# Products with zeros in TensorE's idle time, in the last slots of a two-layer recurrence

**Profiler page.** One profiled execution on the slowest core, in us unless ns is written; L12 is line 12 of the kernel. 1 busy time (PEld: TensorE's weight loads), 2 busy tenths in 40 slices (PEclk: granted clock), 3 DMA queues, 4 the chain that ended last, 5 costly groups with the idle time before them and its releaser, 6 DMA issues.

```text
span 364.9 us, 23285 instructions; the slowest of 8 cores (358.7 to 364.9 us)
## 1 busy us (share of the span) xinstructions
PE 334.2 (92%) x9977; PEld 316.6 (87%) x9977; DVE 263.6 (72%) x1293; ACT 249.1 (68%) x1198; POOL 116.6 (32%) x330
## 2 busy tenths in 40 slices
PE   2577859999999999999999999999999999999974
PEld 0145649999999999999999999999999999999873
DVE  1686877998887867777777777777777777766643
ACT  5665654776677777777777777777777777766632
POOL 2001212333333333333333333333333333333311
PEclk9997666888888888888889999999999999996666
DMA  6993000000000001000000000101000000000000
GB/s 181 298 317 132 2 2 4 4 33 5 32 6 4 32 4 35 4 34 4 33 4 33 6 32 4 35 4 35 4 33 5 32 8 11 26 6 31 5 31 31
DMA packets 5431, 14.11 MB, mean 39 GB/s; under 512 B 720, under 2 KB 976, under 8 KB 5328
## 3 DMA queue, kind: packets, MB, share of 16 engines
q1 hardware_dynamic: 5328, 12.62, 10.7%
HBM read 8.43 MB, written 4.19 MB: 35 GB/s over the span
## 4 chain that ended last, share of the span: by engine, by line
PE 84%; DVE 8%; ACT 4%; issue 2%; DMA 1%; POOLq 0%; POOL 0%; ACTq 0%; DVEq 0%
PE acc L376 28%; PE acc L366 26%; PE acc L346 17%; PE acc L348 9%; PE acc L342 3%; DVE w_lo_in L744 1%; ACT squares L491 1%; DVE arg L800 1%; DVE z L787 1%; ACT h L564 1%; DVE x_peak_parts L656 1%; DMA small_in<-small 1%; PE gate L327 1%; DVE w_lo_rec L744 0%; ACT h_parts L569 0%
## 5 line engine op out<-in xcount | busy, mean ns | idle before, releaser
L787 DVE TENSOR_REDUCE z<-acc 128x32 f32<-128x64 f32 (+1 forms) x389 | 94.6, 244 | 76.8 <-PE acc L376 56.5
L346 PE MATMUL acc<-x_parts,w_hi_in 128*128 128x128 f16 (+1 forms) x768 | 127.9, 253 | 0.0
L348 PE MATMUL acc<-x_parts,w_lo_in 128*128 128x64 f16 (+1 forms) x768 | 117.7, 215 | 0.0
L366 PE MATMUL acc<-h_parts,w_in 128*128 128x16 f16 x2816 | 111.4, 170 | 4.8 <-ACT h_parts L598 3.5
L376 PE MATMUL acc<-h_parts,w_in 128*128 128x32 f16 x2816 | 107.7, 177 | 0.2
L938 POOL TENSOR_TENSOR x_leaked<-h,leak 128x64 f32<-128x64 f32 x127 | 42.5, 335 | 195.1 <-DVE h_parts L808 195.1
L366 PEld LDWEIGHTS acc<-h_parts,w_in 128*128 128x128 f16 x2816 | 94.5, 97 | 7.2 <-ACT h_parts L598 4.2
L376 PEld LDWEIGHTS acc<-h_parts,w_in 128*128 128x128 f16 x2816 | 90.1, 96 | 0.6 <-DVE h_parts L808 0.2
L346 PEld LDWEIGHTS acc<-x_parts,w_hi_in 128*128 128x128 f16 x768 | 76.1, 104 | 2.8
L348 PEld LDWEIGHTS acc<-x_parts,w_lo_in 128*128 128x128 f16 x768 | 76.1, 103 | 0.1
L558 ACT ACTIVATE gate<-z 128x32 f32<-128x32 f32 x256 | 51.0, 201 | 30.1 <-DVE z L787 13.9
(11 more groups left out here) (100 smaller groups left out, 273.4 us busy)
## 6 DMA issues: line engine op xcount, KB each, us to landing
out<-outs SPq DMA_DIRECT2D x15, 256.0 KB, 2.2
x_in<-x SPq DMA_DIRECT2D x5, 512.0 KB, 18.0
w_rec<-wh SPq DMA_DIRECT2D x4, 512.0 KB, 12.8
x_in<-x SPq DMA_DIRECT2D x6, 256.0 KB, 11.0
w_in<-wz SPq DMA_DIRECT2D x2, 512.0 KB, 5.9
w_in<-wx SPq DMA_DIRECT2D x2, 512.0 KB, 13.5
out<-outs SPq DMA_DIRECT2D x1, 192.0 KB, 1.9
out<-outs SPq DMA_DIRECT2D x1, 64.0 KB, 1.5
```

The lines of the kernel that those rows point to most:

```text
L346: nc.tensor.matmul(acc, w_hi[layer][W_IN][:, k, cols], x_parts[:, :, :, k, :], start=False, stop=False, skip_group_check=True)
L348: mm = nc.tensor.matmul(acc[:, 0], w_lo[layer][W_IN][:, k, cols], x_parts[:, 0, :, k, :], start=False, stop=False, skip_group_check=True)
L366: mm = nc.tensor.matmul(acc[:, 0, at, :], w_rec(layer, step, 1)[:, k, g * P:(g + 1) * P], h_parts[layer][:, k, 0, :], start=first and step ...
L787: nc.vector.tensor_reduce(z[layer][:, of(ks), :], acc(chunk), AXIS.X, ALU.add).then_inc(z_made[layer], 1)
```

**Old kernel.**

| what | value |
|---|---|
| time, median of 3 runs | 361.42 us (361.38 to 362.88) |
| span of the profiled execution, slowest core (core 2) | 364.9 us |
| spans of the eight cores in it | 358.7 (core 6) to 364.9 us; core 0: 363.5 us |
| mean granted TensorE clock, core 2, core 0, core 6 | 0.867, 0.879, 0.957 |
| TensorE busy | 334.2 us, 92% |
| VectorE, ScalarE, GpSimd busy | 263.6, 249.1, 116.6 us |
| the nine products with zeros of L460, core 2 | 421 / 437 / 587 ns (least, median, most), at 35 to 47 us |

**Computes.**

```python
# layer 0: h = cond; Wh, Wz are the halves of W
gate = sigmoid(h @ Wh.T + z_t @ Wz.T + b)
h = tanh(h * (1 - alpha) + gate * z_t)          # z = x (128 rows, 128 steps, 512 features)
x = x + hs
# layer 1: h = cond
h = tanh(x_t @ Wx + b + h @ Wh)
x = x + hs
```

**Patch.** From slot 120 on, products of 512 columns with zeros as both operands are put at the end of some slots, with a wait on sums that are then long read, into PSUM banks that hold nothing still wanted: two in slots 120, 121, 124 and 125, three in slots 128, 129, 132, 133 and 134, one in slots 130 and 131. Nobody reads their results.

```diff
+LATE_FILL = {120: 2, 121: 2, 124: 2, 125: 2, 128: 3, 129: 3, 130: 1, 131: 1, 132: 3, 133: 3, 134: 3}
...
                 input_products(lots[1])
                 for n in range(FILL[at] if at < len(FILL) else 0):
                     nc.tensor.matmul(acc1_bank[0][:, :], zeros[:, :P], zeros[:, :], start=True, stop=True)
+                if at in LATE_FILL:
+
+                    spare_bank = acc0_bank[0][0] if at < T else acc1_bank[0]
+                    if at < T:
+                        pe.wait_ge(z_made[0], nth(0, ALONE - 1))
+                    else:
+                        pe.wait_ge(z_made[1], nth(1, ALONE - 1))
+                    for n in range(LATE_FILL[at]):
+                        nc.tensor.matmul(spare_bank[:, :], zeros[:, :P], zeros[:, :], start=True, stop=True)
                 if at == TURN1:
```

**Outcome.** Change in run time: -0.68%.

The changed kernel took 359.69 us against 362.38 us before (medians of 22 runs each); the ratio is 0.9932, with a 95% interval of 0.9909 to 0.9955. That is 0.0068 x 362.38 = 2.5 us less. The ratio is that of the fast runs, without those that one die's lower clock made longer; the medians of all runs lie 2.7 us apart.

The account below looks back on a forecast made before the run. TensorE was taken to set the pace up to slot 119 and to be on the path in the later low-clock stretches; -3.8 + 0.6 + 0.4 = -2.8 us gave 358.6 us, taken as 358.9 us, range 357.0 to 362.0.

Parts of the forecast that it names:

- The step that half of the input pairs' time comes back: Slots 122 to 131: 48 input pairs take 0.08 us each instead of 0.16 us, 3.8 us gained on core 2.
- The step that took that core for all: Slots 122 to 131: core 2's 3.8 us, with nearly all pairs in low stretches, entered the kernel's sum.
- the 2.6 us that the prediction set beside the 3.8 us: Slots 122 to 131: about 2.6 us lost on a core with one low stretch fewer than core 2.
- The cost of the added products: Slots 120 to 125 cost 0.6 us, slots 130 and 131 0.4 us; the last eight slots' threes fit.
- The estimate of 0.22 us for one product: Added products of 512 columns: 0.22 us each at full clock, estimated from 437 ns at a low clock.
- The 0.3 us that the prediction kept back for a low stretch that stays on some core: After slot 120: 358.9 us taken instead of 358.6 us, since a low stretch may stay and the slowest core counts.
- The feared other side: Added products don't hold the clock, run at 0.44 us, overrun 6.2 us; about 364.5 us if half do; slower 0.15.

**Why the prediction was right in its time and not in two of its terms.**

**Main cause: the granted clock.** Before, it fell to 0.50, 1.2 GHz, on every core several times in the last 40 us, and of the 48 pairs of layer-1 input products (one of 128 and one of 64 columns, four pairs to a lot) in slots 122 to 131, between 24 and 45 on a core, 32 on average, started at that level. With the added products it is 1.00, 2.4 GHz, to the last product on all eight cores, and the stretch from slot 119's last lot to TensorE's end fell from a mean of 35.55 to 32.91 us. That is shown, not argued: with the same 25 products cut from 512 to 16 columns, the low stretches came back and the kernel took 363.0 us, the same as before (ratio 1.0014, interval 0.9985 to 1.0042), while the whole change gives 0.9932 (0.9909 to 0.9955). The Trainium skill ("TensorE: Matmul & The Clock Gate", "Part 1: The HAM clock gate") names these two levels, an idle and a busy one; the traces agree, with 0.50 and 1.00.

**The step that half of the input pairs' time comes back was right.** The prediction read 0.16 us per pair at the low clock and 0.08 us at the full one, 48 pairs, 3.8 us on the core with three low stretches. A pair now takes 0.08 us. On that core the tail fell from 36.38 to 32.92 us, 3.46 us, and with some 0.3 us of cost added back (below) 3.7 us. That isn't all from pairs: 43 of the 48 started at the low clock there, 43 x 0.08 = 3.4 us. Lots that ran low were 1.54 us apart, at the full clock 1.17 us: 0.37 us, of which four pairs make 0.32 us, and the narrower products between them the rest. The prediction left out that part and took five pairs too many, and the two nearly cancel.

**The step that took that core for all was too large.** The 3.8 us stood in the sum for the kernel; the mean of the eight tails fell by 2.64 us, about 2.9 us with the cost added back. Cores with a low stretch less gave 2.1 us (35.03 to 32.91 us on core 0), 2.4 us with the cost added back, near the 2.6 us that the prediction set beside the 3.8 us and didn't use.

**The cost of the added products was oversized: 1.0 us said, about 0.3 us measured.** The prediction held 0.44 us of products in each of slots 120, 121, 124 and 125 against 0.3 us of wait, and charged 0.6 us; it had 0.4 us for the single products of slots 130 and 131. (It counted 26 products; there are 25, 8 and 17, which the sum doesn't use.) Between lots that ran at the full clock, slots 124 and 125 took 5.62 us before (core 0) and 5.66 us after, 0.04 us for four products; slots 120 and 121 took 5.98 us (core 4 before) and 6.00 us. The rows of slots 124 and 125, of core 0 before and then after, cut to the lots' first products, the waits and one slot's zeros:

```profile
336.19 0.19 PE L342 MATMUL acc<-scale_row,b_stat 128*128 128x64 bf16 x1
...
338.77 0.46 PE L366 MATMUL acc<-h_parts,w_in 128*128 128x16 f16 x12 [0.25 <-ACT h_parts L569]
...
341.00 0.46 PE L366 MATMUL acc<-h_parts,w_in 128*128 128x16 f16 x12 [0.24 <-ACT h_parts L569]
...
341.81 0.19 PE L342 MATMUL acc<-scale_row,b_stat 128*128 128x64 bf16 x1
```

```profile
330.76 0.19 PE L343 MATMUL acc<-scale_row,b_stat 128*128 128x64 bf16 x1
...
332.53 0.56 PE L377 MATMUL acc<-h_parts,w_in 128*128 128x32 f16 x16
332.94 0.59 PE L470 MATMUL acc<-zeros 128*128 128x512 f16 x2
333.38 0.45 PE L367 MATMUL acc<-h_parts,w_in 128*128 128x16 f16 x12
...
336.42 0.19 PE L343 MATMUL acc<-scale_row,b_stat 128*128 128x64 bf16 x1
```

The 0.3 us of wait was an average. At the full clock the four waits were 0.60, 0.24 (core 4), 0.25 and 0.24 us (core 0), so slot 120 had room, and the other three lacked some 0.19 us each. The room was larger than the wait, because a wait is counted from the modelled end of the product before, and the next can start ahead of that end: slot 124's last products end at 332.53 + 0.56 = 333.09 us by their row, and the first added one started at 332.94 us. That is 0.15 us more (0.14 to 0.16 us in the four slots), which leaves only some 0.04 us of overrun in each of the three. In slots 128 and 129 the three products cost nothing: 4.50 us from the last lot of slot 127 to the first of slot 130, before (core 0) as after. In slots 132 to 134 the next step's first product came some 0.2 us later than the third product with zeros would have let it (start at 349.87 us on core 0, where three of 0.216 us from 349.02 us end at 349.67 us). Of the single products in slots 130 and 131 one is on the path: the one in slot 130 holds up slot 131's first lot by 0.22 us (345.96 to 346.18 us). With twice the products the clock was 1.00 too, and the tail grew by 3.72 us, to 364.18 us for the kernel: in slots 124 and 125 each further product cost its full 0.215 us, so the room there is used up.

**The estimate of 0.22 us for one product was right by luck: its working was not.** Three in a row take 0.81 us from the start of the first to the end of the third, and one alone 0.377 us, so (0.81 - 0.377) / 2 = 0.216 us from start to start. The prediction took half of 437 ns as the price at the full clock. That is the length of a row, not the time from start to start, and most of these products of the kernel before ran at a granted clock of 0.81, not 0.50, some 0.26 us apart (core 2 at 37.8 us). At the full clock the length is 0.377 us, as the same nine products on core 6 already showed (376 to 378 ns). The Trainium skill ("TensorE: Matmul & The Clock Gate", "Wait — 56ns, not 53.3ns?") has 215.7 ns for 512 columns at the full clock; the traces agree, with 0.216 us.

**The two misses nearly cancel**, which is why -2.5 us came out as forecast: gross 2.9 us in place of 3.8, cost 0.3 us in place of 1.0. That the number fits so closely is luck; the mechanism, the clock held and the input pairs at full speed, is what the runs showed. The 0.3 us that the prediction kept back for a low stretch that stays on some core had no ground: none stayed in the profiled execution.

**The feared other side didn't come**: products that fail to hold the clock and run at 0.44 us each. All 25 on core 0 ran at the full clock, 376 to 380 ns by their rows.

**Both groups are needed.** With the products of slots 120 to 125 alone the kernel took 361.27 us (ratio 0.9953, 0.9923 to 0.9984), with those of slots 128 to 134 alone 362.30 us (1.0005, 0.9968 to 1.0042); the tails were 1.7 and 1.2 us shorter than before. So for the late group the gain shows in the tails of its profiled execution and not in the time. Each group holds the clock for the slots around it and no further: with the early one alone it fell at about 344 us on core 0, and with the late one alone it was 0.50 in slots 122 and 123 of that core. How few columns would still hold it was not tried.

**What to carry to other kernels.**

Where TensorE's products become narrow and the granted clock falls, look for wide products further on that then run at half speed: their start-to-start time at both levels, times their number, is what the clock is worth. Products with zeros can hold it, and cost nothing as long as they fit into the wait plus the part of the last product's length in which the next may already start; past that each costs its full length. Count the worth core by core: here the mean of the eight cores' tails, 2.64 us, came nearer to the time's 2.5 us than the 3.46 us of the core that was slowest in the one profiled execution.

**What the runs showed of the hardware that was not expected.**

TensorE's busy share didn't tell what the clock would do. Before, on core 2, it was busy for 4.29 of 5 us at 325 to 330 us, and the clock was 0.96 there and 0.50 in the next 5 us; after, on core 0, it was busy for 4.28 of 5 us at 340 to 345 us, and the clock stayed 1.00. What differed is what the time held: the second stretch has two waits filled with products of 512 columns. The clock before fell although no wait of TensorE in the last 40 us was longer than 0.8 us. The Trainium skill ("TensorE: Matmul & The Clock Gate", "Why this matters for your kernels") ties such a fall to idle gaps between bursts of products, longer than any here; the measurement decides: a row of narrow products with short waits was enough to lose the clock. Whether the narrow products or the waits weigh more was not tried apart.
